# Expert stage of a decoder layer: transposes of gathered rows ahead of another expert's output product, and slots kept as rank minus 4096

## The edit

On PE, and in the plan of banks, the transposes of e+2 stand right behind the hidden product of e+1, ahead of the transposes back of e-1 and the output product of e. On DVE, the copy of the rows of e+2 and the target rows (`result_rows`) stand ahead of `gated(e - 1)`; those of expert 2 stand in front of the last two slot lists and behind them. The slot is kept as rank minus 4096 (one instruction less), and the constants that its upper part is compared with are lowered by 128.

```diff
@@ plan_psum
             hidden(e + 1)
+        if e + 2 < NE:
+            transposed(e + 2)
         if e == 0:
             slots(6)
             slots(7)
         else:
             back(e - 1)
         job(("yT", e), "yT_ready", e + 1)
-        if e + 2 < NE:
-            transposed(e + 2)
@@ TensorE
                     expert_hidden(e + 1)
+                if e + 2 < NE:
+                    expert_rows_to_T(e + 2)
                 if e == 0:
                     slot_lists(6)
                     slot_lists(7)
                 else:
                     results_back(e - 1)
                 expert_out(e)
-                if e + 2 < NE:
-                    expert_rows_to_T(e + 2)
@@ VectorE, slots
-            stt(slot.rearrange("p (e t) -> p e t", e=NE), bank(("sel",))[:, 0:P].rearrange("p (e t) -> p e t", e=NE),
+            stt(slotI.rearrange("p (e t) -> p e t", e=NE), bank(("sel",))[:, 0:P].rearrange("p (e t) -> p e t", e=NE),
                 -1.0 - FAR, sel, ALU.add, ALU.mult).then_inc(sem("pos_ready"), 1)
             dve.wait_ge(sem("pos_ready"), 1)
-            link(ts(slotI, slot, float(FAR), None, ALU.add))
             link(ts(posA.bitcast(I32), slotI, SLOT_A - 1, None, ALU.bitwise_and))
-            link(ts(posB.bitcast(I32), slotI, 5, None, ALU.logical_shift_right))
+            link(ts(posB.bitcast(I32), slotI, 5, None, ALU.arith_shift_right))
@@ VectorE, experts
             result_rows(1)
+            expert_rows(2)
             slot_tokens(6)
             slot_tokens(7)
+            result_rows(2)
             for e in range(NE):
+                if 0 < e < NE - 2:
+                    expert_rows(e + 2)
+                    result_rows(e + 2)
                 if e:
                     gated(e - 1)
-                if e + 2 < NE:
-                    expert_rows(e + 2)
-                    result_rows(e + 2)
@@ constants
-    put("iota_b", [0, 1, 2, 3, 4, 5, 6, 7, 8, 9, 99, 99] + [99, 99, 8, 9, 0, 1, 2, 3, 4, 5, 6, 7])
+    put("iota_b", np.array([0, 1, 2, 3, 4, 5, 6, 7, 8, 9, 999, 999] + [999, 999, 8, 9, 0, 1, 2, 3, 4, 5, 6, 7])
+        - FAR // SLOT_A)
```

More of the change, by code:

```diff
@@ L417, in decoder_layer @@
         gt_sum = RC[:, 280:284].bitcast(BF16)
-        slot = RC[:, 288:416]
         slotI = PB[:, 4, 128:256].bitcast(I32)
```

## What the kernel has to compute

```python
logits = x @ Wr + br
top_vals, top_idx = jax.lax.top_k(logits, TOPK)          # TOPK = 2
w = jax.nn.softmax(top_vals, axis=-1)
...
cap = max(int(math.ceil(N / E * CF)), 1)                 # 320
key_mat = jnp.where(flat_idx[None, :] == jnp.arange(E)[:, None], w_flat[None, :], NEG)
kv, ki = jax.lax.top_k(key_mat, cap)
...
xe = x[tok]
h1 = jnp.einsum('ech,ehf->ecf', xe, W1) + b1[:, None, :]
h1 = jax.nn.gelu(h1, approximate=False)
y = jnp.einsum('ecf,efh->ech', h1, W2) + b2[:, None, :]
out = jnp.zeros_like(x).at[tok.reshape(-1)].add((y * gate[..., None]).reshape(-1, H))
out = out.reshape(B, S, H) + hidden_states
return _layer_norm(out, gamma, beta)
```

## Where the time went without the edit

| | before |
|---|---|
| time, median of 3 runs | 327.09 us (326.06 to 327.21) |
| profiled execution, its time / its span | 327.76 us / 326.0 us |
| mean granted TensorE clock, whole span | 0.888 |
| busy share of the span: PE, DVE, ACT, POOL | 75%, 69%, 42%, 46% |
| 250.9 to 282.3 us (experts with transposes still to come): PE busy, granted clock | 27.96 of 31.40 us, 1.00 |
| granted clock in the 40 slices of the span: lowest before the end | 5 tenths (one slice), else 7 tenths |
| 282.3 to 290.0 us (last experts): PE busy | 5.54 of 7.70 us |
| 290.0 to 326.0 us (scatter, read back, layer norms): PE busy | 0.00 of 36.00 us |

### Profiler output for the unedited kernel

How to read it: one execution, slowest core, us unless ns; L and a number is a source line. 1 busy time by engine, 2 the same in 40 slices (tenths; PEclk the granted TensorE clock), 3 DMA queues, 4 the chain that set the end, 5 groups by cost and what they waited for, 6 DMA issues and landing times.

```text
span 326.0 us, 6548 instructions
## 1 busy us (share of the span) xinstructions
PE 244.6 (75%) x2371; PEld 181.7 (56%) x2380; DVE 224.1 (69%) x636; ACT 137.5 (42%) x285; POOL 150.7 (46%) x197
## 2 busy tenths in 40 slices
PE   0897799898974899989999979867788989830000
PEld 0575679788964466756778976333356656520000
DVE  4886839899988689688687566777795235322883
ACT  3676683342443323516545542000034657530575
POOL 4997655888883265120011123000377775471330
PEclk9998599788797799999999976999999999995555
DMA  7787522230005700000002222500001000005203
GB/s 216 288 228 211 184 33 63 32 69 2 3 2 213 305 2 0 3 0 0 2 1 64 67 74 57 135 12 0 3 20 27 0 8 14 16 7 151 107 0 129
DMA packets 26816, 22.42 MB, mean 69 GB/s; under 512 B 11008, under 2 KB 23808, under 8 KB 26272
## 3 DMA queue, kind: packets, MB, share of 16 engines
q1 hardware_dynamic: 25504, 21.29, 21.2%
q0 software_dynamic: 1280, 0.71, 1.0%
HBM read 15.28 MB, written 8.78 MB: 74 GB/s over the span
## 4 chain that ended last, share of the span: by engine, by line
PE 32%; DVE 17%; ACT 4%; issue 3%; DMA 2%; POOL 1%; SPq 0%; ACTq 0%; POOLq 0%; DVEq 0%
PE ring L1091 4%; PE ring L1083 4%; PE ring L771 3%; PE ring L988 3%; PE ring L974 3%; DMA Hb<-ys_dram 2%; ACT KD L1353 2%; DVE stats L1570 1%; PE ring L1037 1%; DVE P L1747 1%; PE ybank L1091 1%; PE ybank L1083 1%; PE ybank L988 1%; PE ring L1003 1%; DVE VZB L1786 1%
## 5 line engine op out<-in xcount | busy, mean ns | idle before, releaser
L735 POOL DMA_INDIRECT VZB<-rows_dram,idx x20 | 21.4, 1070 | 38.9 <-issue 38.3
L856 PE MATMUL ybank<-PB,VZB 128*128 128x64 bf16 x768 | 33.1, 206 | 2.5 <-POOL PB L646 2.4
L856 PEld LDWEIGHTS ybank<-PB,VZB 128*128 128x128 bf16 x768 | 32.5, 109 | 3.6 <-POOL PB L646 2.8
L1250 ACT CAST PB<-P 128x512 bf16<-128x512 f32 x32 | 19.4, 618 | 25.8 <-DVE P L1521 23.1
L744 POOL DMA_INDIRECT ys_dram<-PB,SM x20 | 20.9, 1044 | 13.1 <-DVE PB L1831 8.8
L615 POOL COPY VZB<-Hb 64x128 bf16<-64x128 bf16 x64 | 21.7, 340 | 3.6
L1521 DVE TENSOR_TENSOR P<-ring,M 128x512 f32<-128x512 f32 x32 | 20.5, 682 | 4.1 <-PE ring L821 4.1
L646 POOL TENSOR_TENSOR PB<-P,PB 128x512 bf16<-128x512 f32 x16 | 19.7, 1230 | 7.2 <-ACT PB L1250 6.5
L1323 ACT ACTIVATE M<-ring,VC 128x320 f32<-128x320 f32 x12 | 6.2, 527 | 38.9 <-PE ring L1083 38.9
L1025 PE MATMUL ring<-C,onesb 128*128 128x512 bf16 x77 | 20.0, 399 | 0.4 <-issue 0.2
L1831 DVE SCALAR_TENSOR_TENSOR PB<-ring,VZB 128x128 f32<-128x128 f32 (+1 forms) x24 | 7.7, 348 | 17.5 <-PE ring L1100 17.3
(11 more groups left out here) (287 smaller groups left out, 666.4 us busy)
## 6 DMA issues: line engine op xcount, KB each, us to landing
BIG<-ew_dram SPq DMA_DIRECT2D x2, 2048.0 KB, 10.1
QT<-qsplit_dram SPq DMA_DIRECT2D x8, 192.0 KB
W<-w_dram SPq DMA_DIRECT2D x1, 1124.0 KB, 8.9
X<-x_dram SPq DMA_DIRECT2D x4, 256.0 KB, 5.3
ys_dram<-X SPq DMA_DIRECT2D x1, 1024.0 KB, 3.9
qsplit_dram<-YN SPq DMA_DIRECT2D x4, 256.0 KB, 3.8
ksplit_dram<-YG SPq DMA_DIRECT2D x4, 256.0 KB, 3.1
V<-rows_dram SPq DMA_DIRECT2D x1, 1024.0 KB, 6.0
```

Source lines behind the costliest of these rows:

```text
L735: nc.gpsimd.indirect_dma_start(out=XE[:, pair_slot(r, k), :], out_offset=None, in_=rows, in_offset=bass.IndirectOffsetOnAxis(ap=idx[:, r, ...
L856: last = nc.tensor.matmul(y, VS[:, u % 2, i, wv, r, :], PP[:, wp, HG * (u % 2) + g, at:at + CS], start=(c % TC == 0 and r == wv == wp == 0 ...
L1250: nc.scalar.copy(PP[:, 0, n % 8, :], P32[:, n % 3, :]).then_inc(sem("phi_ready"), 1)
```

## Forecast, written ahead of the run

PE was taken to bound the expert stage, busy 27.96 of 31.40 us. Savings of 3.4 + 0.26 = 3.7 us led to a forecast of 323.5 us, 8 times in 10 between 322.6 and 324.8 us.

## Timing with the edit

New time over old: 0.9857, so faster.

| | before | after |
|---|---|---|
| median of 4 runs each, timed together | 326.57 us (324.57 to 327.21) | 322.68 us (321.74 to 325.03) |
| ratio after to before | | 0.9857, 95% interval 0.9809 to 0.9905 |
| profiled execution, its time / its span | 327.76 / 326.0 us | 325.03 / 323.2 us |
| start of the span to the expert stretch | 244.85 us | 246.94 us |
| expert stretch | 43.88 us | 38.77 us |

What follows compares the result with a forecast made beforehand.

Steps and rivals of the forecast that it cites:

- six waits on PE's path: Expert stage, 250.9 to 282.3 us: all six waits of a hidden product for DVE's row copy should go, 3.4 us.
- the first term: Expert stage on PE: removing the six waits for DVE's copy saves 1.3 + 1.0 + 0.6 + 0.5 = 3.4 us.
- The second term: Slot operation on DVE, ahead of one-hots, lists and gathers: dropping one 0.24 us instruction saves 0.26 us with its gap.
- POOL, which gathers the rows and scatters the results, would keep up: POOL beside the experts: gathers early enough, the closest by three microseconds; scatters keep up coming some 2.5 us earlier.
- The rival by which the kernel gets slower: Expert stage: PE without gaps gets less clock, its work takes 9 us more, kernel about 332.5 us; slower given 0.03.

## Review

### Why the prediction was right in kind and too small in size

The main cause of the measured outcome: six times in the kernel before, PE transposed an expert's rows and then stood until DVE had copied them. In the new order an output product of another expert runs in between, and all six waits are gone. The stretch of the experts, from the start of expert 1's hidden product to the start of the last transposes back, fell from 43.88 to 38.77 us, by 5.11 us; with the new order and the old slots it was 38.78 us. The kernel took 322.68 us instead of 326.57.

- That six waits on PE's path would go was right. With the new order and the old slots, the kernel took 321.57 us against 327.28 us of the kernel before, ratio 0.9811 (0.977 to 0.9852).
- What failed is the size of the first term: the waits were said to "add up to 1.3 + 1.0 + 0.6 + 0.5 = 3.4 us", read from the list of waits. Removing them gave 5.11 us. The list holds only the time in which no matmul is recorded: 3.4 us as rounded there, 3.51 us by the busy times of the stretch. The other 1.60 us were recorded as busy: the same 184 matmuls took 38.96 us before and 37.36 us after, at a granted clock of 1.00 in both. Per round trip that is 0.27 us: about 0.16 us at the end of the transposes, which the next work overlaps if it needn't wait, and 0.10 us at the start of the hidden product, whose first weight load starts together with its first matmul behind a wait and ahead of it without one. The prediction had neither of the two.
- That this part came with the waits, and not with transposes as the neighbour, two runs show. With transposes of a constant put ahead of the hidden products of the changed kernel, but nothing waiting for them, the stretch grew by their issue alone, 1.65 us, and a product took 2.16 us from its start to that of the next work, as in the changed kernel, against 2.26 us behind a wait. With DVE's copy in the kernel before made twice, the waits grew by 3.15 us in all and PE's busy time stayed at 38.96 us, so the part doesn't grow with the wait.
- The Trainium skill describes such an overlap in "TensorE: Matmul & The Clock Gate", sections "Step-by-step: what each phase is for" and "Single matmul latency": the drain of one matmul overlaps the fill of the next, and a single matmul at full clock takes 166 ns on top of its columns. By that figure alone, six round trips would hide an estimated 1.0 us. The page gives the figure for bf16. Here, with f32, the tail of 0.16 us behind the last transposes' issue agrees with it, 0.96 us for six; the other 0.64 us, at the start of the hidden products, are not in it, and the 1.60 us measured decide.
- "Perfetto Trace Analysis", section "Tensor Engine Instruction (MATMUL, LD_WEIGHTS)", of the Trainium skill says that a matmul's end in a profile is computed rather than observed. Here the end that the profile gives for a group of transposes fits the engine that waits for it: DVE's copy starts 0.04 us behind it (250.84 and 250.88 us in the kernel before). The 5.11 us come from starts and don't hang on it.
- The second term, 0.26 us for the dropped slot instruction, was right: from the slot operation to the first list of tokens it took 2.93 instead of 3.19 us. With the new slots in the old order the ratio was 0.9966 (0.9928 to 1.0003), from which 0.26 us can't be read, and the stretch was 43.88 us as before.
- That POOL, which gathers the rows and scatters the results, would keep up was right. PE waited for no gather: the third gather of the second pair started 3.93 us ahead of the transposes that need its rows (245.27 and 249.20 us), where the prediction had three microseconds. The last scatter started 4.68 us behind the start of the last transposes back in both kernels, and the work behind the stretch took 37.27 us before and 37.49 us after.
- The rival by which the kernel gets slower, less clock for a PE without gaps, did not come about: the stretch was granted 1.00 with the waits and without them.

Put right, the sum is 5.11 + 0.26 = 5.4 us. The forecast was 3.6 us (327.09 to 323.5); measured were 4.7 us by the ratio, 3.1 to 6.2 by its interval. On the 327.09 us from which the forecast started, the ratio makes 322.4 us, just below the range of 322.6 to 324.8 us; that the median of 322.68 us lies just inside it is luck. The interval holds the forecast as well as the sum put right, so the changed kernel's time alone can't tell them apart. The stretch can, and so can the new order with the old slots: its ratio, at most 0.9852, is a gain of at least 4.8 of 327.28 us. The two medians, 326.57 and 322.68 us, differ by 3.9 us; medians of four carry the scatter of the code ahead of the experts, whose end lay between 241.60 and 246.94 us in six profiles. What makes that scatter was not followed.

### What to carry to other kernels

When PE hands a tile to another engine and waits for it to come back, price the round trip from starts. Take the time from the start of the hand-over (here the transposes) to the start of what follows the product that waits, and subtract what the two take when nothing waits: 253.75 - 250.35 = 3.40 us before, less 0.33 and 2.16 us, is 0.91 us for three transposes; for two it is 0.78 us. Here the list of waits showed 0.52 to 0.65 us where removal gave 0.85 us on average. Where independent work longer than the round trip stands later in the same stream, moving the hand-over ahead of it can take the whole round trip away. Here it did, at no cost, since the PSUM bank it takes had been emptied by then: PE waited for no bank.

### What the runs showed of the hardware that was not expected

One scatter instruction of POOL took 2.86 us instead of 0.98 us (at 272.13 us after the change), and 2.18 us in the kernel before (at 275.34 us). Each time it ended 0.86 us behind the end of DVE's long sum of two tensors in SBUF (128x2048 f32, 2.28 us from 271.85 us, and 2.27 us from 274.39 us in the kernel before). "GPSIMD Engine Reference", section "1. Specifications", of the Trainium skill says that POOL's SBUF interfaces are shared with VectorE and contended by its instructions with two SBUF inputs; the ends agree with that. In all six profiles the scatter that met this sum took 2.18 to 2.86 us and ended 0.85 to 0.87 us behind it, however late it had started, but no run took the sum away, so the cause is not shown. It cost nothing here, since POOL waited 1.02 us for DVE's results later on (at 281.16 us after the change).
